# Each tile's scatter issued one step later, between POOL's spreading copies and the next tile's roots

### What does this kernel compute?

```python
x = x + tanh(g_xattn[0]) * xattn0(layernorm(x), ctx_2048, ...)   # 16 heads of 8; keys: 64 of context, 64 own
x = x + tanh(g_ffn[0])   * ffn0(layernorm(x), ...)

def ffn0(x, ...):                       # x: 4096 tokens x 128
    logits = x @ gate_w                 # 8 experts, the best one is taken
    xs = x * sigmoid(max(logits))
    routed = swiglu(xs, weights of expert argmax(logits))
    shared = swiglu(x, sh_gate, sh_up, sh_down)
    return shared + routed

x = x + tanh(g_xattn[1]) * xattn1(layernorm(x), ...)             # patches of the context, depooled
x = x + tanh(g_ffn[1])   * ffn1(layernorm(x), ...)               # top 2 of 8 experts
```

### What does the change do?

The scatter moves from the end of POOL's step to the place after the four copies into `vp` and before the roots, and it is for tile s - 17 instead of s - 16. The wait ahead of the second pair of copies is set back by one tile with it: it still asks for every scatter issued in the steps before. POOL's walk gets one more step at its end. Nothing else is changed.

```diff
-                l, f, a, m, c, k, e, o = (stage(i) for i in (0, 1, 4, 7, 9, 13, 14, 16))
+                l, f, a, m, c, k, e, o = (stage(i) for i in (0, 1, 4, 7, 9, 13, 14, 17))
...
                         if half:
                             pool.wait_ge(S["v_half"], a.done())
-                            if a.t > 12:
-                                pool.wait_ge(scattered, 16 * (a.t - 12))
+                            if a.t > 13:
+                                pool.wait_ge(scattered, 16 * (a.t - 13))
...
                     pool.wait_ge(S["v_spread"], a.done())
+                if o:
+                    pool.wait_ge(S["k_placed"], o.quad_done(2, 1))
+                    pool.wait_ge(S["k_score"], o.quad_done(2, 1))
+                    pool.indirect_dma_start(out=sorted_x,
+                                            out_offset=bass.IndirectOffsetOnAxis(ap=posu[:, o.t:o.t + 1], axis=0),
+                                            in_=XN2[:, o.t, :], in_offset=None).then_inc(scattered, 16)
                 if l:
...
-                if o:
-                    pool.wait_ge(S["k_placed"], o.quad_done(2, 1))
-                    pool.wait_ge(S["k_score"], o.quad_done(2, 1))
-                    pool.indirect_dma_start(out=sorted_x,
-                                            out_offset=bass.IndirectOffsetOnAxis(ap=posu[:, o.t:o.t + 1], axis=0),
-                                            in_=XN2[:, o.t, :], in_offset=None).then_inc(scattered, 16)
...
-            walk_flat(NT, 16, step)
+            walk_flat(NT, 17, step)
```

### What does the profiler show before the change?

The page is one execution under the profiler, slowest core; times in us unless marked ns, Lnnn a source line. Parts: engine busy times, 40 slices in busy tenths (PEclk is TensorE's granted clock), DMA queues, the critical chain, the costliest instruction groups (busy, mean ns, idle before and its releaser), DMA issues. The chain is left out here.

```text
span 487.3 us, 20904 instructions
## 1 busy us (share of the span) xinstructions
PE 442.4 (91%) x6871; PEld 347.2 (71%) x6872; DVE 370.7 (76%) x1201; ACT 277.7 (57%) x775; POOL 318.8 (65%) x780
## 2 busy tenths in 40 slices
PE   5779999989999999997997999987997799999998
PEld 3456776757766676764666888864655799998997
DVE  3669999978898989954768666546765788888984
ACT  2468898967988898874235544434233444434431
POOL 3845765566777777767723565577826989898530
PEclk9899999988999999999999999999999799999999
DMA  7941231111111011200245767741000011111001
GB/s 226 411 170 36 48 38 26 26 37 30 34 32 33 22 34 33 37 16 23 75 132 157 227 217 222 217 138 32 20 9 13 16 48 38 38 38 33 22 25 32
DMA packets 37387, 37.28 MB, mean 77 GB/s; under 512 B 20441, under 2 KB 31505, under 8 KB 36817
## 3 DMA queue, kind: packets, MB, share of 16 engines
q0 software_dynamic: 7552, 20.20, 13.2%
q1 hardware_dynamic: 29200, 16.06, 12.3%
q10 hardware_dynamic: 576, 0.26, 0.2%
HBM read 24.82 MB, written 7.86 MB: 67 GB/s over the span
## 5 line engine op out<-in xcount | busy, mean ns | idle before, releaser
L974 DVE TENSOR_REDUCE negm<-PS 128x4 f16<-128x512 f32 x128 | 82.0, 682 | 0.3
L711 ACT ACTIVATE pexp<-PS 128x512 f32<-128x512 f32 x128 | 69.4, 595 | 6.9 <-PE PS L1378 6.5
L1720 PE MATMUL PS<-w,vp 128*128 128x128 f32 x512 | 63.1, 277 | 0.0
L1720 PEld LDWEIGHTS PS<-w,vp 128*128 128x128 f32 x512 | 60.4, 194 | 0.0
L1391 PEld LDWEIGHTS PS<-pexp,vp 128*32 128x32 f32 x2048 | 33.7, 111 | 26.9 <-issue 19.8
L1391 PE MATMUL PS<-pexp,vp 128*32 128x64 f32 x2048 | 49.5, 226 | 0.7 <-ACT ktp L748 0.3
L1614 PE MATMUL PS<-xsT,wst 128*128 128x128 f32 x320 | 44.5, 282 | 3.1 <-ACT xsT L819 1.3
L1614 PEld LDWEIGHTS PS<-xsT,wst 128*128 128x128 f32 x320 | 38.8, 191 | 8.0 <-issue 5.4
L576 POOL DMA_INDIRECT sorted_x<-VALL,posu x32 | 33.2, 1039 | 13.4 <-issue 7.2
L606 POOL DMA_DIRECT2D wst<-in_rt_gate_up_dram x40 | 21.6, 539 | 29.3 <-PE PS L1614 21.1
L1305 DVE TENSOR_TENSOR vp<-PS,xnT 128x1024 f32<-128x1024 f32 x32 | 38.6, 1207 | 0.8 <-PE PS L1697 0.8
(11 more groups left out here) (246 smaller groups left out, 1250.8 us busy)
## 6 DMA issues: line engine op xcount, KB each, us to landing
wst<-in_rt_gate_up_dram POOLq DMA_DIRECT2D x40, 256.0 KB, 3.6
xs<-sorted_x SPq DMA_DIRECT2D x40, 64.0 KB, 3.0
sorted_y<-YS POOLq DMA_DIRECT2D x40, 64.0 KB, 3.1
out_dram<-X SPq DMA_DIRECT2D x32, 64.0 KB
X<-in_x_dram SPq DMA_DIRECT2D x1, 1536.0 KB, 8.6
CK<-in_ctx_k_dram SPq DMA_DIRECT2D x1, 1536.0 KB, 12.0
CV<-in_ctx_v_swapped_dram SPq DMA_DIRECT2D x1, 1536.0 KB, 16.2
rdn<-in_rt_down_dram POOLq DMA_DIRECT2D x1, 1024.0 KB, 10.7
```

What stands on the lines that cost most here:

```text
L711: nc.scalar.activation(pexp[:, j, :], PS[:, 2 + j % 2, :], ACT.Exp).then_inc(S["exped"], 1)
L974: dve.tensor_reduce(negm[:, a.par, :, j], PS[:, j % 2, :].rearrange("p (g k) -> p g k", g=G), AX.X, ALU.max, negate=True).then_inc(S["maxe ...
L1720: nc.tensor.matmul(PS[:, 6 + y.par, 0:D], z[:, y.par, e, :], w1[:, e * D:e * D + D], start=(e == 0), stop=False)
```

### What were the times without the change?

| | |
|---|---|
| time, median of 3 | 494.89 us |
| the profiled execution: its time / its span | 488.86 / 487.3 us |
| busy in the span: PE, DVE, ACT, POOL | 91%, 76%, 57%, 65% |
| from 105 to 216 us (111 us): PE, DVE, ACT, POOL busy | 104.68, 95.33, 90.05, 82.32 us |
| the scatter (L576): count, busy, mean | 32, 33.2 us, 1039 ns |
| first and last scatter start | 100.0 and 243.0 us |

### What was predicted before the run?

The prediction took a DVE-POOL ring of 5.75 us to bound the step: +14.5 us for 12 steps, up to 3 us absorbed, -1 us for landing waits, net +10 to +11 us on 494.89, so 505.5 us, between 497 and 512.

### Faster or slower?

Run time went up by 2.2%.

The changed kernel takes 502.92 us (median of 10 runs, 499.37 to 509.27) against 492.91 us before (10 runs, 488.77 to 499.54): a ratio of 1.0215, 95% interval 1.0164 to 1.0266. It is slower, by 1.6 to 2.7%, so whether the loss is over or under 2% is left open. A program's executions fall into a faster and a slower state, and ratios and intervals here compare only faster ones while the medians are of all runs, so that a ratio can differ from that of two medians. The profiled execution took 500.06 us with a span of 498.5 us, 11.2 us over the 487.3 us of before.

What follows compares the result with a forecast made beforehand.

Steps and rivals of the forecast that it cites:

- closed ring: DVE and POOL, 105 to 216 us: mv releases POOL, rstd releases DVE's xn; once around is 5.75 us.
- The scatter adds 1.21 us to the usual step: Between mv and rstd: 1.04 us of scatter and its 0.17 us of idle are put in, 1.21 us.
- About 12 steps pay; one in four doesn't: Of 15 steps with an rstd behind the scatter, about 12 pay, +14.5 us; where POOL is late it costs nothing.
- DVE's waits for PE absorb up to 3 us: From 105 to 216 us, DVE's 3.1 us of waits for PE can absorb up to 3 us of the delay.
- The wait for landed scatters saves 1 us: From 105 to 216 us, the 1.2 us wait disappears, as the scatter is nearly a step old: -1 us.
- Making the scatter one step later costs and brings nothing by itself: Scatter of tile s - 17: the prediction gave no term apart from the landing wait's -1 us.
- The drain keeps its end: End of the stage: the last eight scatters still follow DVE's last placings; no time added.
- PE is the true limit and the delay is absorbed: PE, busy 104.68 of 111 us, limits; buffers absorb DVE's delay: 493 us; no chance of its own (within 2%: 0.40).

### Why was the prediction right, and where it missed?

The time was forecast at 505.5 us, between 497 and 512 us, from 494.89 us (ratio 1.021); it came to 502.92 us (from 492.91 us, ratio 1.0215 with an interval of 1.0164 to 1.0266). The main cause is the one forecast: the scatter occupies POOL for 1.04 us, and the change puts it between the event of DVE that releases POOL (the statistics of tile s - 7, `mv`) and the result of POOL that DVE can't do without (the root of the first layernorm, `rstd`, for `xn`, the normalised tile with which DVE ends its step). DVE and POOL form a closed ring there, and the usual step grew from 5.75 to 6.95 us. With the scatter behind that root instead of in front of it, and all else as changed, the kernel took 486.67 us, 16 us less. That the total came out so near the forecast is partly luck: two of its smaller terms were read from waits that lie elsewhere, and a gain was left out, and these errors nearly cancel.

- *The scatter adds 1.21 us to the usual step.* Right in effect, 1.20 us. It is put together a little differently: POOL is idle for 0.29 us ahead of the scatter and not 0.17 us, so that 1.33 us are inserted, of which about 0.1 us doesn't reach DVE. DVE's wait before `xn` grew from 0.31 to 1.50 us, which is the whole growth of the step.
- *About 12 steps pay; one in four doesn't, as POOL is late there anyway and the scatter only changes sides of the copies.* Right as a count against the kernel before: at full clock, three kinds of step grew by 1.20 to 1.28 us and the one in which POOL had been late by 0.21 us. The reason was only half right. In the changed kernel POOL isn't late in that step: it waits 0.83 us for `mv` behind the multiplication by the score, and the step takes 6.97 us, like a usual one (6.95 us). The move takes away the lateness and puts about as much into the tight half. Against a kernel in which the scatter is one step later but stays at the end of the step, this step grew as well, from 6.28 to 6.97 us. An addition of 1.04 us on POOL put in the same place, with the scatter left where it was, made also the late step longer (from 6.76 to 7.82 us) and cost 19.3 us in all (ratio 1.0411, 1.0344 to 1.0477). So it is POOL's time in this half of the ring that costs, and no DMA is needed for it.
- *DVE's waits for PE absorb up to 3 us.* This step missed: the three kinds of step carry the growth in full. Of the 3.1 us of such waits that the forecast read from the stretch of 105 to 216 us, 2.2 us (at 207 and 212 us) lie behind the last `xn` (195.26 us), outside the ring, and in the last four steps before it there is none; instead PE's weight loads, whose transpose takes `xn`, waited for it 7.6 us in 10 steps from 105 to 216 us, where it was 3.2 us in 4.
- *The wait for landed scatters saves 1 us.* This term was too small, and its source was the wrong wait. The 1.2 us that it was taken from stand at 211.66 us, behind the last `xn`, where nothing was gained: from the last `xn` to the first load of the second stage it is 51 us in both kernels. The wait that cost something was one of 1.82 us at 104.27 us, just ahead of the stretch that was read. Behind a scatter that was itself late, it held the step to 8.62 us; with the later scatter alone this step takes 5.69 us, and in the changed kernel, with a scatter in its tight half, 7.08 us.
- *Making the scatter one step later costs and brings nothing by itself.* The forecast gave it no term apart from that 1 us, and this missed. With the lateness alone, scatter at the end of the step as before, the kernel took 485.0 us against 490.99 us, ratio 0.9935 (0.9868 to 1.0002; an effect of zero is just inside). The traces put the gain at 6.1 us from the `xn` of tile 16 to that of tile 31 (91.95 for 98.09 us): 2.9 us in the step of the last point; 1.5 us in the three steps behind it, where TensorE's granted clock was 0.50 from 108 to 112 us in the kernel before and 1.00 here; and 1.7 us in three steps where POOL is late, as the scatter right behind the multiplication by the score stands 0.79 us for the product and one step later 0.17 us.
- *What the +10.0 us (502.92 less 492.91) are made of.* By the medians, about -6 us for the lateness and +16 us for the place (502.92 less 486.67, the two kernels that differ in nothing but the order of roots and scatter); by the traces, from the `xn` of tile 16 to that of tile 31, -6.1 and +18.2 us (110.10 less 91.95), of which about 1 us is the clock; by the ratios, -0.65% and +2.8% (1.0215 / 0.9935 = 1.028). Against the kernel with the later scatter all 15 steps pay. The forecast had 14.5 us for the place, 3 us of absorption that did not happen, and 1 us of gain where there were about 6.
- *The drain keeps its end.* Right: the last `xn` is 11.6 us later, the first load of the second stage 11.7 us later.
- *PE is the true limit and the delay is absorbed*, the rival at 493 us. Ruled out by a swap of two neighbours: with the scatter behind the roots instead of in front of them, all else as changed, the kernel took 486.67 us against 490.99 us (ratio 0.991, 0.9871 to 0.9949). PE's work is the same in it and in the changed kernel.

The granted clock has a small part. Over 105 to 216 us it was 0.97 before, 0.94 after and 1.00 with the lateness alone. In the changed kernel the three steps around two stretches at reduced clock (155 to 163 us, granted clock 0.57, and 172 to 177 us, 0.66) took 22.71 us, where three of the same kinds at full clock took 21.66 us: about 1 us of the 11 in the profiled executions. The growth of the four steps from 25.16 to 29.05 us was read at full clock in both kernels, so the clock isn't its cause. Whether the change brings such stretches about, or whether they come and go by run, isn't settled: the kernel with the roots ahead of the scatter had 0.91 in its profiled execution, and by its timed runs it was still faster than before.

The Trainium skill, in SBUF — State Buffer, section "SBUF: two separate sides", says that while VectorE runs an operation in one of its two-port modes, GpSimd is locked out of the port pair that they share and can't write the descriptors of its DMAs. In the changed kernel the scatter starts at the same moment as DVE's `xr` (197.85 us; 0.34 us, fp32, one tensor input) and takes 1.04 us, as it did at the end of the step; its mean is 1026 ns after and 1039 ns before. So no lengthening is seen here, and the cost of the place is not this one; in which mode `xr` ran, no run shows.

### What carries over to other kernels?

Before moving work within an engine that is mostly free, look for the ring that it stands in: from the event that releases the engine to the result that another engine waits for, added time counts nearly in full, and between that result and the next release it is free as far as the engine's own wait reaches. That wait (0.98 us for POOL here) shows on which side there is room; a wait of the consumer that is small but occurs in nearly every step (12 in 15 steps here, 0.31 us the usual one) shows that the other side has none. Ask too whether the engine has a second result that somebody needs: with the scatter behind the roots, DVE's choice of experts waited 0.69 us for POOL's sum, and that step grew from 6.54 to 7.19 us. A wait read from a stretch has to lie in the ring: two that the forecast counted stood behind its end, and the one that mattered stood just ahead of the stretch. And when a change does two things, such as a later step and another place, time each by itself: here one seems to gain and the other lost more.

### What did the runs show of the hardware?

- An indirect DMA of 128 rows of 512 bytes occupies POOL for 1.04 us (median, before and after; 0.96 to 1.31 us), at the end of the step or in its middle, which is as long as an addition of 128x512 fp32 there (1.04 us). The Trainium skill, in DMA: Bandwidth & Descriptors, section "Latency and other measured facts", puts the first byte of a DMA issued by GpSimd at about 1 us, for the work of emitting it. POOL's busy time for one scatter, 1026 ns on average in the changed kernel, is near that; when the first byte moved, no run here shows.
- POOL's dependence on its own last result is not free for a DMA: a scatter right behind the operation that writes its source stood 0.79 to 0.89 us, one whose source was written a step earlier 0.17 us, or about 0.53 us in the steps where three short additions stand in front of it. Behind the copies into `vp`, which it was made to wait for, it stood 0.29 us.
- TensorE's granted clock can stay at the lower of its two levels, 1.2 GHz, for 20 us while PE is recorded as busy: 0.51 from 132 to 153 us in the kernel with the roots ahead of the scatter, with PE busy for 21.00 of 21 us. Four steps there took 32.68 us (`xn` of tile 21 to that of tile 25), against 25.01 us at full clock. PE had a gap just before the fall: it was busy for 0.89 of 2 us from 130 to 132 us. The kernel before had the same order, busy for 0.36 of 2 us from 104 to 106 us and a clock of 0.50 from 107 to 113 us. Not every gap is followed by a fall: in the changed kernel PE was busy for 2.90 of 4 us from 104 to 108 us, and the clock stayed at 1.00.
